# Every third cell scatter of the two-expert stage adds to its cell, and the ones of the loops go only to written cells

### What is the reference?

```python
h = jax.nn.gelu(jnp.einsum('nd,edf->enf', xf, W1) + b1[:, None, :], approximate=False)
y = jnp.einsum('enf,efd->end', h, W2) + b2[:, None, :]
out = jnp.einsum('ne,end->nd', w_dense, y).reshape(B, S, D)
out = _layer_norm(out + x, gamma, beta)
...
row = jnp.concatenate([edge_index[0], loop])
col = jnp.concatenate([edge_index[1], loop])
deg = jax.ops.segment_sum(jnp.ones_like(col, dtype=jnp.float32), col, num_segments=n_nodes)
norm = dinv[row] * dinv[col]
msg = h[row] * norm[:, None]
out = jax.ops.segment_sum(msg, col, num_segments=n_nodes)
```

### Which lines change?

Scatter number c of the 144 that the two-expert stage issues (numbers 80 to 223) is issued with an add where c - 80 leaves 2 when divided by 3: 48 of them. The other 96, and all scatters of other stages, write as before. The ones for the loops are no longer added to the counts of these 48 columns of `times_seen`, since the diagonal holds a one already. For this the one addition over 416 columns becomes three, with two chain steps more.

```diff
+TWO_FIRST = 80
...
+    def adds_count(c):
+        return 0 <= c - TWO_FIRST < TWO_COUNTS and (c - TWO_FIRST) % COUNT_LOT == COUNT_LOT - 1
...
             nc.gpsimd.indirect_dma_start(out=t_cells, out_offset=bass.IndirectOffsetOnAxis(ap=cell[:, c:c + 1], axis=0),
-                                         in_=times_seen[:, c:c + 1], in_offset=None).then_inc(counted.sem, 16)
+                                         in_=times_seen[:, c:c + 1], in_offset=None,
+                                         compute_op=ALU.add if adds_count(c) else ALU.bypass).then_inc(counted.sem, 16)
...
-    LOOP_STEPS = 5
+    LOOP_STEPS = 7
...
-        nc.vector.tensor_tensor(times_seen[:], times_seen[:], near, ALU.add).then_inc(ch.sem, 1)
+        two = slice(TWO_FIRST, TWO_FIRST + TWO_COUNTS)
+        written = lambda t: t.rearrange("p (a r) -> p a r", r=COUNT_LOT)[:, :, 0:COUNT_LOT - 1]
+        for part in (slice(0, TWO_FIRST), slice(TWO_FIRST + TWO_COUNTS, RUN)):
+            nc.vector.tensor_tensor(times_seen[:, part], times_seen[:, part], near[:, part], ALU.add).then_inc(ch.sem, 1)
+        nc.vector.tensor_tensor(written(times_seen[:, two]), written(times_seen[:, two]), written(near[:, two]), ALU.add).then_inc(ch.sem, 1)
...
                 def _(pool):
+                    assert seen[0] == TWO_FIRST
                     for q in range(TWO_COUNTS // COUNT_LOT):
                         pool.wait_ge(g.hid_ready.sem, g.hid_ready.at(q + 1))
                         count_edges(pool, COUNT_LOT)
```

### Where does the old version spend its time?

How to read it: one execution, slowest core, us unless ns; L and a number is a source line. 1 busy time by engine, 2 the same in 40 slices (tenths; PEclk the granted TensorE clock), 3 DMA queues, 4 the chain that set the end, 5 groups by cost and what they waited for, 6 DMA issues and landing times. The chain is left out here.

```text
span 3875.5 us, 60067 instructions
## 1 busy us (share of the span) xinstructions
PE 3145.6 (81%) x17249; PEld 2570.3 (66%) x17249; DVE 2105.4 (54%) x5995; ACT 1562.1 (40%) x4195; POOL 2339.1 (60%) x2298
## 2 busy tenths in 40 slices
PE   4777787469688887668369999978799999996896
PEld 3777776236445554557269999954578778886795
DVE  5888888734555554522401111264577777777423
ACT  4666776223332322322212222122466666665331
POOL 2766775667777777667644343325488877881352
PEclk8666777579899899789789999988999999996898
DMA  7977775010588887257467787655799999992666
GB/s 229 298 193 188 210 211 147 1 28 17 172 281 279 278 281 253 60 176 207 134 187 244 231 256 230 189 157 165 224 261 270 263 259 262 265 268 66 204 212 206
DMA packets 491972, 780.96 MB, mean 202 GB/s; under 512 B 154329, under 2 KB 296994, under 8 KB 491394
## 3 DMA queue, kind: packets, MB, share of 16 engines
q1 hardware_dynamic: 359986, 501.76, 40.6%
q0 software_dynamic: 122608, 266.94, 27.9%
q10 hardware_dynamic: 9056, 8.43, 0.7%
HBM read 603.29 MB, written 173.59 MB: 200 GB/s over the span
## 5 line engine op out<-in xcount | busy, mean ns | idle before, releaser
L1772 POOL DMA_INDIRECT eg_early<-t_edge,src_i x312 | 488.3, 1565 | 155.4 <-issue 88.1
L881 POOL DMA_INDIRECT featT<-t_att,src_i x416 | 408.5, 982 | 182.7 <-issue 101.4
L289 POOL DMA_INDIRECT t_cells<-times_seen,cell x416 | 410.5, 987 | 173.1 <-issue 124.9
L881 POOL DMA_INDIRECT sum_rows<-t_row,src_i x416 | 396.0, 952 | 130.1 <-issue 121.7
L1088 PE MATMUL ps<-ag_hot,ag_msg 128*128 128x128 f32 x1664 | 389.4, 393 | 98.0 <-issue 87.1
L1820 PE MATMUL ps<-eg_w,eg_rT 128*128 128x256 f32 x1664 | 434.7, 384 | 0.0
L1088 PEld LDWEIGHTS ps<-ag_hot,ag_msg 128*128 128x128 f32 x1664 | 337.1, 282 | 130.2 <-issue 117.2
L1499 PE MATMUL ps<-cv_cells,cv_high 128*128 128x384 f32 (+2 forms) x1200 | 322.8, 349 | 84.8 <-DMA cv_cells<-t_cells 84.8
L1221 PEld LDWEIGHTS ps<-sum_hot,sum_rows 128*128 128x128 f32 x1664 | 219.5, 201 | 231.0 <-DMA sum_rows<-t_row,src_i 125.7
L1221 PE MATMUL ps<-sum_hot,sum_rows 128*128 128x128 f32 x1664 | 270.0, 304 | 81.4 <-DMA sum_rows<-t_row,src_i 80.2
L1820 PEld LDWEIGHTS ps<-eg_w,eg_rT 128*128 128x128 f32 x1664 | 285.0, 191 | 61.1 <-issue 39.4
(11 more groups left out here) (454 smaller groups left out, 6575.9 us busy)
## 6 DMA issues: line engine op xcount, KB each, us to landing
cv_cells<-t_cells SPq DMA_DIRECT2D x225, 384.0 KB, 3.7
t_pre<-sum_kept SPq DMA_DIRECT2D x156, 512.0 KB
eg_early<-t_pre SPq DMA_DIRECT2D x156, 512.0 KB, 7.5
t_cells<-zeros SPq DMA_DIRECT2D x21, 1664.0 KB
cv_cells<-t_cells SPq DMA_DIRECT2D x75, 448.0 KB, 4.4
xn<-in_L_ffn_W SPq DMA_DIRECT2D x57, 512.0 KB
xn<-in_L_ffn_expert_w SPq DMA_DIRECT2D x110, 256.0 KB, 3.6
ag_trow<-t_dst SPq DMA_DIRECT2D x87, 256.0 KB
```

Source lines behind the costliest of these rows:

```text
L289: nc.gpsimd.indirect_dma_start(out=t_cells, out_offset=bass.IndirectOffsetOnAxis(ap=cell[:, c:c + 1], axis=0), in_=times_seen[:, c:c + 1], ...
L881: nc.gpsimd.indirect_dma_start(out=rows[:, j, :], out_offset=None, in_=table, in_offset=bass.IndirectOffsetOnAxis(ap=src_i[:, n:n + 1], ax ...
L1772: nc.gpsimd.indirect_dma_start(out=early[:, q % ES, n % 2, :], out_offset=None, in_=t_edge, in_offset=bass.IndirectOffsetOnAxis(ap=src_i[: ...
```

### How long did it take before?

| what | value |
|---|---|
| median of 3 runs | 3873.96 us |
| lowest and highest | 3872.36, 3875.69 us |
| profiled execution, its own time | 3877.24 us |
| span of the profile | 3875.5 us |
| GpSimd busy | 2339.1 us (60%), 2298 instructions |
| TensorE busy | 3145.6 us (81%), 17249 matmuls |
| granted TensorE clock, mean | 0.871 |
| the 416 cell scatters (L289) | 410.5 us busy, mean 987 ns |

### What was expected?

GpSimd was taken to set the end of the two-expert stage, so extra scatter time lands on the path: 3873.96 us plus 27.8 us for 48 adds gives 3902 us, range 3872 to 3908.

### Did it help?

Change in run time: +0.77%.

The changed kernel takes 3904.36 us (median of 9 runs) against 3874.83 us for the kernel before (10 runs). The ratio is 1.0077, with a 95% interval of 1.0066 to 1.0087: 29.8 us longer (3874.83 x 0.0077), between 25.6 and 33.7. The profiled execution has a span of 3901.9 us, 26.4 more than the 3875.5 of before.

What follows compares the result with a forecast made beforehand.

Steps and rivals of the forecast that it cites:

- That GpSimd ends the stage: Two-expert stage: GpSimd scatters nearly back to back until 1006.8 us, after ScalarE's rows (1002.7) and SyncE's last stores (1003.0).
- The price of an add, taken from another pass: Adding gathers of 2 KB rows take 1541 ns, a writing scatter 962: 0.58 us more, taken over to single numbers.
- The sum in the stage: Two-expert stage: 48 adds at 0.58 us more each make it 27.8 us longer.
- That nothing is given back: After the two-expert stage: the next one starts with GpSimd again, so it gives back none of the added time.
- The small parts: Two extra VectorE steps take well under a microsecond; the adds could lengthen the closing of the block by a few us.
- The bound on the other side: Two-expert stage: if an add costs less than a write, it shortens by some 2 us at most, to 3872 us.

### Why was the prediction right?

The prediction was 3902 us, and 3904.36 us were measured (range 3872 to 3908). Main cause: each of the 48 scatters that add keeps GpSimd 0.66 us longer than a write, 31.8 us in all, and with the writes around them its scatters take 33.7 us longer, in a stage that GpSimd already ended by 4.6 us. So the edge pass that follows opens 35.4 us later.

- **That GpSimd ends the stage.** Right. GpSimd issued its scatters back to back, 1.265 us apart, and waited for TensorE for only 8.3 us. The strongest test: with 48 other scatters left out, so that GpSimd has time to spare, the same 48 adds still gave it 31.8 us more work, and the next pass opened only 0.6 us later (1005.20 us against 1004.62). And a memset behind each lot, with no add at all, let the pass open 23.9 us later and the kernel take 24.8 us more.
- **The price of an add, taken from another pass.** Right in kind, 0.08 us too small. In the kernel before, gathers of 2 KB rows that add took 1541 ns and a writing scatter 962, which gave the predicted 0.58 us for each add and 27.8 us in all. An add of one number per partition takes 1.61 us between writes and 1.55 us behind other adds. So the price belongs to the add and hardly depends on the row's length or on the direction: moved bytes differ by 512 times (2 KB and 4 bytes), times by at most 5%. What GpSimd does in the added time is not shown.
- **The sum in the stage was too small.** The edge pass opened 35.4 us later, not 27.8. The busy times of GpSimd's 144 scatters sum to 173.7 us against 140.0: 31.8 of these 33.7 us are the adds themselves (78.19 us against 46.40 for the third scatters of the lots), and the other 1.9 are the writes. Those just behind an add sum to 49.4 us instead of 46.8 (0.98 us as the median instead of 0.96, and eight of them 1.16 to 1.42 us), the second ones of the lots to 0.7 less than before. Then about 0.5 us of waits and gaps, 0.2 of a later start and 1.1 of a longer closing, the time from the last scatter to the next pass (4.55 us against 3.49).
- **That nothing is given back.** Of the 35.4 us, 9.0 are given back in the profiled pair, and the timed difference is 29.8 us (25.6 to 33.7). The immediate reason for most of it is the late gated edge pass: 727.7 us from the start of its first adding gather to that of its last, 735.1 before. It is not shown to be an effect of the adds. That length was 738.1 us with the loop counts alone, 739.2 and 733.2 with a third of the scatters left out (without and with adds), 736.8 with 144 adds, 743.2 with the 48 adds first and 730.7 with the memsets, for the same work. Nearly all of this is GpSimd's waiting for the loads that its adding gathers add to: 67.3 us before, 60.5 in the changed kernel, and 73.0, 73.2, 65.0, 70.3, 78.9 and 65.6 in the others in the same order; without it the pass is 664.3 to 668.2 us long in all eight. With the adds first the kernel lost 39.9 us (32.9 to 46.8) where the edge pass opened 32.0 later, with 144 adds the span grew by 96.5 us where the opening moved by 89.5. Executions of the unchanged kernel before differ by as much, from 3868.53 to 3888.70 us in one set of 25. So the rest of the kernel moves some us either way, and the near hit of the total is in part luck: a stage term 7.6 us too small met a part of it. Why those loads come earlier or later, and whether that goes with the kernel or with the single execution, stays open.
- **The small parts.** With the loop counts changed alone the kernel took 1.0000 (0.9986 to 1.0014) of before, so the longer chain on VectorE costs nothing that can be measured, as predicted. That the closing of the stage might grow by a few us was held possible. It took 3.49 to 3.51 us in three kernels without adds (the one before, the loop counts alone, the memsets), 4.55 with 48 adds spread out, 3.68 with 144 adds and 5.21 with the 48 adds first, where the last scatter only writes. So it grew by 1.7 us at most and not with the number of adds; the reason is not shown.
- **The bound on the other side was mis-sized.** The prediction held that a cheaper GpSimd could shorten the stage by some 2 us, to 3872 us. Its own rows put GpSimd's last scatter (ended at 1006.8 us) already 3.8 us behind the last store issued (1003.0), and GpSimd's drain, which has to end before the block does, ended at 1009.4 us only, 4.6 us behind SyncE's. With 48 of the 144 scatters left out the pass opened 5.6 us earlier and the kernel took 0.9972 (0.9962 to 0.9983) of before: 0.28% faster, where at most 0.2% was foreseen, though the interval still holds 0.2%.

The Trainium skill, Perfetto Trace Analysis, section "DMA Instruction — SWDGE (GPSIMD)", says that the end which the profiler gives a DMA issued by GpSimd is when GpSimd has finished generating descriptors, not when the data has moved. The trace agrees in so far as the longer row of an add is GpSimd's own time: the next scatter starts 0.30 us behind an add as behind a write, and where GpSimd had time to spare, 48 adds raised its busy time by 31.8 us, and the share of time in which the DMA engines are busy from 0.05 to 0.16, with the next pass only 0.6 us later. When the data of an add have moved no row here shows.

The Trainium skill, DMA: Bandwidth & Descriptors, section "SWDGE vs HWDGE vs iDMA", says that accumulating in a DMA is only to be had from GpSimd. No run here tried another engine.

### What carries over to other kernels?

Before an engine is given more to do, look at who ends the block: here TensorE was busy in nearly all of the 170 us from 820 to 990, yet GpSimd's scatters ended the block, so what was put on GpSimd was paid in full: 0.66 us for an add, and 0.5 us for a memset of 0.65 us, which hid a part of itself in the gap behind it. To size an engine's lead or slack, count to the end of its DRAIN in the view of the block's line, not to its last instruction: counted so, GpSimd was 4.6 us behind SyncE here, and with a third of its scatters left out the next pass opened 5.6 us earlier. An add in an indirect DMA is priced per instruction on GpSimd, and a row of the same kind elsewhere in the trace gave that price to within 0.08 us (0.58 for 0.66) even at a very different row length. The sum over the stage still came out 7.6 us too small.

### What did the runs show of the hardware?

- The price of an add depends a little on what stands ahead of it: 1.61 us between writes, 1.55 behind another add; a write behind an add takes 0.98 us instead of 0.96 (medians).
- The software queue shows more packets with adds: 122608 before, 127984 with 48 adds, 138736 with 144, which is 112 more for each add of 128 numbers, while the bytes of that queue stay at 266.94 MB.
- The sequencer of GpSimd runs far ahead of its work. In the kernel before its drain began at 991.6 us while scatters went on until 1006.8, some 12 of them at 1.265 us; with 144 adds it began at 1073.8 us and they went on until 1096.1, again 12 at 1.86 us.
- A memset of 0.65 us between two scatters costs 0.5: it starts at once behind the first, and the gap before the next is 0.17 us instead of 0.30.
